# A sixteen-expert mixture that computes only the chosen tokens, in blocks of 128 rows, with its choice made in the stage before

## The chip, the cores and the metric

One NeuronCore of a Trainium2 chip runs the whole program. The metric is the device time of one execution in microseconds (us). Fewer is better. The engines are TensorE (PE, with its weight loads PEld), VectorE (DVE), ScalarE (ACT), GpSimd (POOL) and SyncE (SP), each with its own queue of instructions, in order, synchronised by semaphores.

## The reference

Two decoder layers act on x[16, 128, 256] in float32. Each layer is attention, cross attention and a feed-forward mixture, each followed by `x = layernorm(x + part(x))`. The change is in the last mixture (layer 1: 16 experts, 4 chosen for each token, and one shared expert):

```python
scores = sigmoid(x @ gate_w.T)                       # [2048, 16]
_, topk_idx = top_k(scores + expert_bias, 4)
topk_w = take(scores, topk_idx); topk_w /= sum(topk_w)
combine = zeros(2048, 16).at[row, topk_idx].set(topk_w)
ffn(x, wg, wu, wd) = silu(x @ wg.T) * (x @ wu.T) @ wd.T    # 256 -> 128 -> 256
routed = sum over e of combine[:, e] * ffn(x, w_gate[e], w_up[e], w_down[e])
y = routed + ffn(x, shared weights)
```

Of the 2048 x 16 pairs of token and expert, 2048 x 4 = 8192 have a weight other than zero. The layer-0 mixture (64 experts, 6 chosen, at most 48 tokens for one expert) is touched in small things only.

## The kernel before, in words

The token tensor is 16 rows (here "row" is a tile of 128 tokens x 256). The program is a chain of stages with a barrier of all engines after each (`end_layer`), and internal DRAM tensors `rows[n]` between them:

- `front` (tiles A_, B_, C_; 0 to about 440 us): layer-0 attention, cross attention and the choice for the 64 experts. It is written out without a loop (`run_slots`), the order of steps being the list `order`. The choice is made for groups of rows by `choose(k, g)` on DVE: scores, best groups, best experts, one-hot tensors (L541), their sum (L547), picked weights and places (L559 to L577), `spot` (L581), on ACT the multiplication of `spot` by token numbers (step "weigh", L803), on PE 6 matmuls a row into a table (step "table", L957).
- `experts` (D_), `conv_attention` (F_): up to about 1200 us. F gathers rows of the layer-0 mixture by indirect DMA on POOL (L1501) and adds them up on DVE (L1568).
- `latent_attention` (G_; 1205 to 1568 us): cross attention with a latent cache. It is a pipeline of three stages over the 16 rows: `run_rows(engine, order, step, 3)` calls the steps of `order`, each with its lag, and each engine walks through the same list; most of it is a hardware loop over pairs of rows. The weights of the last mixture are loaded beside it in 16 parts (step "raw", SP) and split into a high and a low half (step "split": L117 and L120 on DVE, L125 on ACT). Its output row z is stored to `rows[3]` (L1801).
- `mixture` (H_; 1569 us to the end): a row is loaded, transposed (L2195), split in halves; the logits are made (L2202) and the choice follows on DVE (L2312 to L2327). Then, for 4 groups of 4 experts and the shared one, gate and up products (L2214: 3 matmuls of half precision parts for each product, 512 columns), silu on ACT (L2262), multiplication by the routing weight on POOL (L2281) and by up on DVE (L2339), 4 transposes (L2222), and the down products (L2232: 3 matmuls of 256 columns for each expert). Every expert is computed for every token; the weight is zero where it was not chosen. Norm and store end a row.

`Weights.start` issues loads on ACT's queue (L69). `Event`/`Tally` are counters kept in semaphores, `Chain`/`Sequence` add a semaphore wait after each DVE instruction of a chain.

Of the kernel before, what the change touches and what calls it, by code (L numbers as in the profile page):

```python
# [15 lines left out]
P = 128  # L16
# [234 lines left out]
E_MOE, TOPK, CAP = 64, 6, 48  # L251
F_MOE = 96
# [4 lines left out]
def front(nc, sems, const, x_in, wq, wk, wv, wo, ctx_in, wqT, wkT, wvT, bq, bk, bv, cross_mask,  # L257
          gate_w, bias_rows, token_at, slot_of, weight_of, ahead, x_out):
# [21 lines left out]
    with ExitStack() as ctx:  # L280
# [153 lines left out]
        def _(sp):  # L434
# [25 lines left out]
            sp.wait_ge(z_stored, 16 * NB)  # L460

        @block.vector
        def _(dve):
            link = Sequence(dve, s_dve)
            dve.memset(v_tok[:, :, :, HD:HC], 1.0).then_inc(s_ones, 1)
            dve.memset(eps[:, :], EPS).then_inc(s_ones, 1)
            link(dve.memset(earlier[:, RB, :], 0.0))

# [14 lines left out]
            def choose(k, g):  # L483
# [45 lines left out]
                if k == 4:  # L529
                    apart(dve, const)  # L530
                    for n in range(R4):
                        ins = dve.max(etop[:, n, :], masked[:, n, :])
                    link(ins)
                    apart(dve, const)
                    for n in range(R4):
                        ins = dve.max_index(eidx[:, n, :], etop[:, n, :], masked[:, n, :])
                    link(ins)
                    link(dve.tensor_copy(eidx_f[:, 0:R4, :], eidx[:, 0:R4, :]))
                if k == 5:
                    tabled.wait(dve, g - 1)  # L540
# [34 lines left out]
                if k == 11:  # L575
# [4 lines left out]
                    tabled.wait(dve, g - 1)  # L580
                    dve.tensor_tensor(spot[:, 0:R4, :, :],  # L581
                                      const["iota"][:, 0:CAP].unsqueeze(1).unsqueeze(1).to_broadcast(RP),
# [8 lines left out]
                if k == 12:  # L591
                    tabled.wait(dve, g)
                    if g == 0:
                        ins = dve.tensor_copy(table[:, :], p_c[0:E_MOE, 0:CAP])
                    else:
                        ins = dve.tensor_tensor(table[:, :], table[:, :], p_c[0:E_MOE, 0:CAP], ALU.add)
# [88 lines left out]
            dve.tensor_scalar(table[:, :], table[:, :], 1.0, 0.0, ALU.subtract, ALU.max).then_inc(table_read.sem, 1)  # L685
# [38 lines left out]
        def _(act):  # L724
            act.wait_ge(s_ones, 2)

            def step(name, k, b):
# [70 lines left out]
                if name == "weigh":  # L798
                    for g in weigh_at[b]:
                        spots_ready.wait(act, g)  # L800
                        first, rows = GROUP_ROWS[g]
                        for n in range(rows):
                            ins = act.activation(spot[:, n, :, :], spot[:, n, :, :], ACT.Copy,  # L803
                                                 scale=const["token"][:, first + n:first + n + 1])
                        ins.then_inc(weighed.sem, 1)
                if name == "turnC":
# [3 lines left out]
                       .then_inc(xT_out.sem, 1)  # L810
                if name == "logits":
# [9 lines left out]
        def _(pe):  # L821
# [6 lines left out]
            def step(name, k, b):  # L828
# [121 lines left out]
                if name == "table":  # L950
                    for g in table_at[b]:
# [4 lines left out]
                        for n, j in pairs:  # L956
                            ins = pe.matmul(p_c[0:E_MOE, 0:CAP], onehot[:, n, j, :], spot[:, n, j, :],  # L957
# [714 lines left out]
def latent_attention(nc, sems, const, x_in, ctxT_in, weights, ahead, x_out):  # L1672
# [14 lines left out]
    with ExitStack() as ctx:  # L1687
# [44 lines left out]
        z = sb("z", [P, 2, D])  # L1732
# [13 lines left out]
        z_stored = [sems("G_z_stored0"), sems("G_z_stored1")]  # L1746
# [14 lines left out]
        spare = wo[:, 6:, :].rearrange("p h n -> p (h n)")  # L1761
        raw_size = 2 * ahead.high.shape[1] * ahead.cols

        def in_spare(name, shape):
            if name == "raw_weights":
                return spare[:, 0:raw_size].rearrange("p (a q n) -> p a q n", a=2, q=shape[2])
            return spare[:, raw_size:raw_size + raw_size // 2].rearrange("p (q n) -> p q n", q=shape[1])

        ahead.begin_split(sems, in_spare)
        order = [  # L1770
            (2, "mask", 0), (3, "out", 3), (2, "score", 0), (3, "norm", 0), (1, "turn_x", 0),
            (2, "softmax", 0), (3, "scale", 0), (1, "latent", 0), (2, "score", 1), (2, "softmax", 1),
            (2, "normalise", 0), (1, "project", 0), (1, "project", 1), (2, "score", 2), (2, "turn_p", 0),
            (2, "normalise", 1), (1, "turn", 0), (2, "score", 3), (2, "mix", 0), (1, "turn_k", 0),
            (2, "softmax", 2), (2, "softmax", 3), (2, "turn_p", 1), (2, "out", 0), (2, "mix", 1),
            (2, "normalise", 2), (1, "project", 2), (1, "turn", 1), (2, "normalise", 3), (2, "turn_p", 2),
            (2, "out", 1), (2, "mix", 2), (1, "project", 3), (2, "turn_p", 3), (1, "turn", 2), (2, "out", 2),
            (2, "mix", 3), (1, "split", 0), (1, "turn", 3),
            (1, "raw", 0)]
# [4 lines left out]
        def _(sp):  # L1784
            credit_transfers(sp, z_stored)

            def step(name, k, b, par, half):
                if name == "raw":
# [734 lines left out]
```

## Time and profile before

| | us |
|---|---|
| median of 3 runs | 1922.43 |
| lowest and highest | 1920.88, 1927.54 |
| the profiled execution | 1919.25 |
| its span, first to last instruction | 1917.5 |
| busy in the span: PE, DVE, ACT, POOL | 1647.3, 1080.8, 833.2, 581.6 |
| mean granted TensorE clock (1 is full) | 0.933 |
| DMA moved | 85.99 MB |

The span is cut into stages by the tile prefixes A to H. A busy time is the union of an engine's instructions; matmul ends are modelled, so the distance between the starts of two groups of matmuls says more on PE's pace than their durations.

### The profile page before, as it was taken

How to read it: one execution, taken by the hardware profiler on the slowest of the kernel's cores; microseconds unless marked ns; L12 is line 12 of the kernel's file. 1: busy time of each engine (PE TensorE's matmuls, PEld its weight loads, DVE VectorE, ACT ScalarE, POOL GpSimd, SP SyncE). 2: the span in 40 equal slices, each digit the busy share in tenths (PEclk: the TensorE clock that was granted, in tenths of full speed). 3: DMA queues.
4: the chain of work that ended last, by engine and by line, in shares of the span. 5: the costliest groups of instructions: out<-in, count | busy, mean ns of one | idle time of the engine just before them, and what ended most of it. 6: DMA issues, size and time to landing. Idle time of an engine off the chain costs nothing. (4 is left out here: it accounts for less than half of the span.)

```text
span 1917.5 us, 34955 instructions
## 1 busy us (share of the span) xinstructions
PE 1647.3 (86%) x10260; PEld 1319.3 (69%) x10260; DVE 1080.8 (56%) x2920; ACT 833.2 (43%) x2581; POOL 581.6 (30%) x676
## 2 busy tenths in 40 slices
PE   3988888735846999999999998799999979999998
PEld 1776666523425888788788887466666658888887
DVE  3357667673435654554465453266666646666665
ACT  2676657312312544444444443355565642222222
POOL 0010001005443554455355432133333322222221
PEclk9799889756977999999999999799999989999999
DMA  3011111006835112112211110111111100000000
GB/s 112 22 54 52 43 42 53 14 4 170 238 89 121 23 27 35 30 23 34 30 28 23 20 51 6 41 41 41 57 39 39 54 20 15 19 16 16 25 16 11
DMA packets 77700, 85.99 MB, mean 45 GB/s; under 512 B 17153, under 2 KB 64545, under 8 KB 77569
## 3 DMA queue, kind: packets, MB, share of 16 engines
q1 hardware_dynamic: 59680, 60.03, 10.8%
q0 software_dynamic: 7680, 19.41, 6.6%
q10 hardware_dynamic: 10208, 4.95, 1.1%
q8 instruction: 65, 1.06, 0.2%
q14 instruction: 67, 0.54, 0.1%
HBM read 72.82 MB, written 11.53 MB: 44 GB/s over the span
## 5 line engine op out<-in xcount | busy, mean ns | idle before, releaser
L1513 POOL TENSOR_TENSOR F_rot<-F_r_cos,F_r_sin 128x512 f32<-128x512 f32 x96 | 123.3, 1289 | 79.5 <-DVE F_r_sin L1609 79.5
L2267 ACT ACTIVATE H_hT_high<-H_h_masked 128x512 fp32r<-128x512 f32 (+1 forms) x80 | 45.5, 568 | 204.7 <-DVE H_h_masked L2345 200.2
L1370 PE MATMUL F_p_proj<-F_high,F_x_high 128*128 128x512 f32 x256 | 115.6, 452 | 20.1 <-ACT F_x_high L1457 11.6
L2281 POOL TENSOR_TENSOR H_gated<-H_gate,H_weight 128x512 f32<-128x512 f32 x64 | 67.4, 1054 | 193.2 <-ACT H_gate L2262 186.6
L1427 PE MATMUL F_p_y<-F_wo,F_oT 128*128 128x256 f32 x512 | 122.1, 382 | 0.2 <-ACT F_oT L1486 0.2
L1480 ACT ACTIVATE F_probs<-F_p_s,F_nmax 128x128 f32<-128x128 f32 x256 | 90.6, 368 | 38.9 <-DVE F_nmax L1614 38.7
L1501 POOL DMA_INDIRECT G_wo<-slot_y,F_rows_at x96 | 93.4, 973 | 43.4 <-issue 26.5
L1427 PEld LDWEIGHTS F_p_y<-F_wo,F_oT 128*128 128x128 f32 x512 | 94.2, 192 | 11.6 <-ACT F_oT L1486 0.5
L1370 PE MATMUL F_p_proj<-F_high,F_x_low 128*128 128x512 f32 x256 | 102.2, 399 | 0.0
L1370 PE MATMUL F_p_proj<-F_low,F_x_high 128*128 128x512 f32 x256 | 102.0, 398 | 0.0
L1961 ACT ACTIVATE G_probs<-G_p_s,G_nmax 128x128 f32<-128x128 f32 x256 | 90.4, 381 | 26.4 <-DVE G_nmax L2043 26.4
L1985 POOL TENSOR_TENSOR G_pn<-G_probs,G_rinv 128x512 f32<-128x512 f32 x64 | 66.5, 1040 | 111.6 <-DVE G_rinv L2048 111.6
L1623 DVE COPY F_pT<-F_p_t 128x512 f32<-128x512 f32 x64 | 44.0, 687 | 87.4 <-PE F_p_t L1410 87.4
L1606 DVE TENSOR_TENSOR F_r_cos<-F_p_proj,F_rope 128x512 f32<-128x512 f32 x96 | 65.5, 682 | 40.2 <-PE F_p_proj L1370 40.2
L2339 DVE TENSOR_TENSOR H_h<-H_p_u,H_gated 128x512 f32<-128x512 f32 x64 | 44.3, 692 | 73.2 <-POOL H_gated L2281 71.5
L1518 POOL TENSOR_TENSOR F_pn<-F_probs,F_rinv 128x512 f32<-128x512 f32 x64 | 69.5, 1087 | 49.6 <-DVE F_rinv L1619 49.5
L2232 PE MATMUL H_p_y<-H_high,H_hT_high 128*128 128x256 f32 x272 | 80.6, 296 | 0.0
L756 ACT ACTIVATE A_probs<-A_p_score,A_nmax 128x128 f32<-128x128 f32 x256 | 73.9, 396 | 15.0 <-DVE A_nmax L618 15.0
L881 PEld LDWEIGHTS A_p_o<-A_v_tok,A_pT 128*128 128x128 f32 x512 | 69.8, 208 | 10.2 <-ACT A_pT L762 9.0
L2232 PE MATMUL H_p_y<-H_low,H_hT_high 128*128 128x256 f32 x272 | 75.7, 278 | 0.0
L2232 PE MATMUL H_p_y<-H_high,H_hT_low 128*128 128x256 f32 x272 | 75.6, 278 | 0.0
L1370 PEld LDWEIGHTS F_p_proj<-F_high,F_x_high 128*128 128x128 f32 x256 | 49.4, 193 | 36.9 <-ACT F_x_high L1457 12.2
(355 smaller groups left out, 4739.0 us busy)
## 6 DMA issues: line engine op xcount, KB each, us to landing
D_w_gu<-L_w_gate_up SPq DMA_DIRECT2D x32, 384.0 KB, 5.2
G_wo<-L_w_experts SPq DMA_DIRECT2D x16, 408.0 KB, 3.5
D_w_d<-L_w_down SPq DMA_DIRECT2D x32, 192.0 KB, 6.5
D_raw_weights<-L_w_pack SPq DMA_DIRECT2D x16, 256.0 KB, 6.1
slot_y<-D_ys POOLq DMA_DIRECT2D x32, 96.0 KB, 5.2
A_xs<-x SPq DMA_DIRECT2D x16, 128.0 KB, 2.3
B_zs<-ctx SPq DMA_DIRECT2D x16, 128.0 KB, 2.2
rows<-B_z SPq DMA_DIRECT2D x16, 128.0 KB, 1.8
```

The lines of the kernel that those rows point to most:

```text
L756: ins = act.activation(probs[:, k, g, :], bank(k)[:, g * P:(g + 1) * P], ACT.Exp, bias=nmax[:, k, g:g + 1])
L881: ins = pe.matmul(p_o[:, h * HC:(h + 1) * HC], pT[:, k % 2, g * P:(g + 1) * P], v_tok[:, two, h, :], start=True, stop=True)
L1370: ins = pe.matmul(p_proj[k % 2][:, :], x[:, t, :], w[:, t, k * U:(k + 1) * U], start=(n == 0), stop=(n == len(halves) - 1))
L1427: ins = pe.matmul(p_y[:, 0:D], oT[:, k % 2, j * P:(j + 1) * P], wo[:, h, :], start=(h == 0), stop=(h == NH - 1))
L1480: ins = act.activation(probs[:, k % 2, s], p_s[k % 2][:, s], ACT.Exp, bias=nmax[:, k % 2, j:j + 1], accum_out=sums[:, k % 2, j:j + 1])
L1501: pool.indirect_dma_start(out=rows[:, par % 2, j, :], out_offset=None, in_=slot_y, in_offset=bass.IndirectOffsetOnAxis(rows_at[:, par % 2, ...
L1513: pool.tensor_tensor(rot[:, k % 2, :], r_cos[:, k % 2, :], r_sin[:, k % 2, :], ALU.add)\
L1518: pool.tensor_tensor(pn[:, k % 2, :].rearrange("p (j t) -> p j t", j=4), probs[:, k % 2, :].rearrange("p (j t) -> p j t", j=4), rinv[:, k ...
L1961: ins = act.activation(probs[:, k % 2, s], p_s[k % 2][:, s], ACT.Exp, bias=nmax[:, k % 2, j:j + 1], accum_out=sums[:, k % 2, j:j + 1])
L1985: pool.tensor_tensor(pn[:, k % 2, :].rearrange("p (j t) -> p j t", j=4), probs[:, k % 2, :].rearrange("p (j t) -> p j t", j=4), rinv[:, k ...
L2232: ins = pe.matmul(p_y[:, 0:D], h_half[:, k % 2, j * P:(j + 1) * P], w[:, e, :], start=(e == 0 and w is wd_high and h_half is hT_high), sto ...
L2281: pool.tensor_tensor(gated[:, k % 2, :].rearrange("p (e f) -> p e f", e=4), gate[:, k % 2, :].rearrange("p (e f) -> p e f", e=4), weight[: ...
```

## The change

1. **The choice moves into the stage before.** `latent_attention` gets a fourth pipeline stage and is written out in full (`peel=NB // 2`, no hardware loop). For each row: PE transposes z (turn_z), makes logits and counts; ACT copies and applies tanh; DVE makes the choice (route) and the address of each of the 4 copies of a token (place). The steps "raw" and "split", the stores of z and `rows[3]` as an input are gone; the weights are loaded as they are, a part a row.
2. **Scatter.** POOL writes each row of z four times, by indirect DMA, into `mix_x`: 304 blocks of 128 tokens (39.8 MB), each expert having its own slots, rows 0 to 11 (part A) apart from rows 12 to 15 (part B). The scatters of rows 14 and 15 are issued in the next stage.
3. **Clearing.** `front` writes zeros over all of `mix_x`, with 38 DMAs of 1 MB on ACT's queue, three for each of rows 0 to 12.
4. **Tables.** DVE makes for each part a table of blocks (which block to load, whose expert it is): 63 entries for A, 31 for B, constant numbers that hold for any choice; pieces for A run at the end of G, those for B in H.
5. **The new mixture**: 110 turns (63 blocks of A, then 31 of B mixed with 12 shared rows, then 4 shared rows). SP and PE read the block number and the expert from the table into a register each turn. A turn is 2 transposes, 2 float32 matmuls of 256 columns, silu, a product, 1 transpose, 1 float32 matmul of 256 columns and a copy, in a pipeline of four slots. Outputs are stored in DRAM; for each row POOL gathers its 4 outputs, DVE adds them with their weights, norm and store follow.
6. **In front**: one-hot tensors, places and `spot` are bf16; the sum over six one-hots is 3 additions; the table's matmuls are bf16 with 96 columns in place of float32 with 48; ACT's weigh writes two halves of a token number.

```diff
 # front
+        onehot = sb("C_onehot", [P, RB, TOPK, E_MOE], BF16)
+        spot = sb("C_spot", [P, RB, TOPK, CAP], BF16)
...
                 if k == 6:
-                        dve.tensor_reduce(chosen[:, 0:R4, :], onehot[...].rearrange("p r k e -> p r e k"), AX.X, ALU.add)
+                        link(dve.tensor_tensor(pairs3[:, 0:R4, :, :], onehot[:, 0:R4, 0:TOPK // 2, :],
+                                               onehot[:, 0:R4, TOPK // 2:TOPK, :], ALU.add))
+                        link(dve.tensor_tensor(chosen[:, 0:R4, :], pairs3[:, 0:R4, 0, :], pairs3[:, 0:R4, 1, :], ALU.add))
+                        dve.tensor_tensor(chosen[:, 0:R4, :], chosen[:, 0:R4, :], pairs3[:, 0:R4, 2, :], ALU.add)
...
                 if name == "turnC":
+                    for n in range(3 * b, min(3 * b + 3, CLEARS)):
+                        part = to_clear[n * CLEAR * P:(n + 1) * CLEAR * P].rearrange("(c p) n -> p c n", p=P)
+                        act.dma_start(part, zeros[:, :].unsqueeze(1).to_broadcast([P, CLEAR, D])).then_inc(s_cleared, 16)
...
-                            ins = pe.matmul(p_c[0:E_MOE, 0:CAP], onehot[:, n, j, :], spot[:, n, j, :],
+                            ins = pe.matmul(p_c[0:E_MOE, 0:2 * CAP], onehot[:, n, j, :],
+                                            token[:, n, j, :, :].rearrange("p a c -> p (a c)"),
 # latent_attention: order
+            (2, "softmax", 0), (3, "scale", 0), (1, "latent", 0), (2, "score", 1), (4, "count", 0), (3, "turn_z", 0),
+            (2, "softmax", 1), (2, "normalise", 0), (1, "project", 0), (1, "project", 1),
+            (3, "logits", 0), (2, "score", 2), (2, "turn_p", 0),
+            (2, "normalise", 1), (4, "place", 0), (1, "turn", 0), (4, "scatter", 0), (2, "score", 3), (2, "mix", 0),
...
                 if name == "out":
                     if k == 0:
                         pe.wait_ge(y_ready.sem, y_ready.at(b - 1, 1))
+                        pe.wait_ge(tanh_ready.sem, tanh_ready.at(b - 1, 1))
+                        pe.wait_ge(places_ready.sem, places_ready.at(b - 2, 1))
...
+                if name == "scatter" and b < NB - LATE_SCATTERS:
+                    pool.indirect_dma_start(
+                        out=routing.x_of, out_offset=bass.IndirectOffsetOnAxis(routing.at[:, b, k:k + 1], 0),
+                        in_=z[:, b, :], in_offset=None).then_inc(s_scattered, 16)
 # mixture, PE
+            def gate_up(i):
+                xT_out.wait(pe, i)
+                h_ready.wait(pe, i - 2)
+                for t in range(KD):
+                    ins = pe.matmul(p_gu[i % 2][:, 0:2 * F].rearrange("p (m f) -> p m f", m=2), xT[:, i % 2, t, :],
+                                    w_gu[:, :, t, bass.ds(expert[i] * F, F)], start=(t == 0), stop=(t == KD - 1))
+            def load_expert(i):
+                expert[i] = E_MIX if kind == "shared" else pe.value_load(table[0:1, 1, j:j + 1], min_val=0, max_val=E_MIX)
+            for i in range(N + 3):
+                for lag, part in ((0, turn), (1, gate_up), (2, turn_h), (3, down)):
+                    if 0 <= i - lag < N:
+                        part(i - lag)
+                    if lag == 1 and i + 1 < N:
+                        load_expert(i + 1)
 # mixture, POOL
+            for n in range(NB):
+                if n in PART_STARTS:
+                    for m in range(YB):
+                        pool.wait_ge(y_stored[m], 16 * len(range(m, blocks, YB)))
+                summed.wait(pool, n - RB4)
+                for k in range(K_MIX):
+                    pool.indirect_dma_start(out=rows[:, n % RB4, k, :], out_offset=None, in_=routing.y_of[n // A_ROWS],
+                                            in_offset=bass.IndirectOffsetOnAxis(routing.at_y[:, n, k:k + 1], 0))
+                if n >= 1:
+                    var_ready.wait(pool, n - 1)
+                    pool.tensor_tensor(mv[:, 3:4], mv[:, 2:3], const["minus_half"][:, :], ALU.pow)
```

On SP the new mixture keeps six blocks loaded ahead (`XB = 6`), and DVE combines one of rows 0 to 11 every three or four turns of part B.

## Rows read from the trace of the kernel before

**Rows 1.** The page, part 4: the chain that ended last, by line
```profile
PE H_p_g L2214 5%; PE H_p_u L2214 4%; PE H_p_y L2232 4%; PE H_p_t L2222 1%; POOL H_gated L2281 0%; PE H_p_l L2202 0%; PE H_p_a L2195 0%; DVE H_h_masked L2345 0%; DMA H_xs<-rows 0%; ACT H_gate L2262 0%; DVE H_h L2339 0%; DVE H_hT_low L2349 0%; DVE H_tidx_f L2318 0%; POOL H_mv L2287 0%; POOLq L2090 0%
```

**Rows 2.** Busy us by stretch: PE, PEld, DVE, ACT, POOL, clock, DMA share, GB/s
```profile
0.00:384.00 384.00, 294.17 (x2183) 230.43 (x2184) 230.60 (x698) 220.79 (x624) 30.32 (x98) 0.89 0.17 49
384.00:441.00 57.00, 18.39 (x123) 14.50 (x121) 37.51 (x138) 6.73 (x18) 0.74 (x2) 0.56 0.01 3
...
1240.00:1540.00 300.00, 286.36 (x1718) 199.87 (x1717) 193.06 (x545) 178.31 (x728) 109.04 (x131) 1.00 0.15 43
...
1700.00:1800.00 100.00, 100.00 (x642) 89.52 (x640) 65.79 (x165) 28.57 (x63) 23.92 (x25) 1.00 0.06 20
```

**Rows 3.** The chain in order of time, its first piece: start us, us, what
```profile
1569.20 2.05 DMA H_xs<-rows
```

**Rows 4.** Tiles G_z and H_z: min/median/max ns, first and last start us
```profile
L2064 DVE TENSOR_SCALAR G_z<-G_y,G_mv x16: 403/410/415, 1257.0 to 1565.8; 128x256 f32<-128x256 f32 x16
...
L2362 DVE TENSOR_SCALAR H_z<-H_y,H_mv x16: 404/410/1096, 1606.3 to 1913.7; 128x256 f32<-128x256 f32 x16
```

**Rows 5.** Timeline of PE: start us, us, what (float32 matmuls, transposes, logits)
```profile
1169.44 1.89 PE L1427 MATMUL F_p_y<-F_wo,F_oT 128*128 128x256 f32 x8
1171.17 1.05 PE L1390 MATMUL F_p_a<-F_v_raw,F_band 128*128 128x128 f32 x8
...
1585.75 0.60 PE L2222 MATMUL H_p_t<-const_ident,H_h 128*128 128x128 f32 x4
1586.18 0.52 PE L2202 MATMUL H_p_l<-H_gw,H_xT 128*128 128x16 f32 x4
1586.55 0.48 PE L2214 MATMUL H_p_g<-H_high,H_x_high 128*128 128x512 f32 x1
```

**Rows 6.** Groups by line and form: count, busy us, mean ns, idle before
```profile
L2248 ACT ACTIVATE H_xT<-H_p_a 128x256 f32<-128x256 f32 x16 | 6.2, 385 | 23.7 <-DVE H_x_low L2307 23.7
...
L2262 ACT ACTIVATE H_gate<-H_p_g 128x128 f32<-128x128 f32 x16 | 4.1, 259 | 0.0
...
L2339 DVE TENSOR_TENSOR H_h<-H_p_u,H_gate 128x128 f32<-128x128 f32 x16 | 4.7, 292 | 2.4 <-PE H_p_u L2214 0.4
...
L120 DVE TENSOR_TENSOR H_low<-G_wo 128x816 f32 x14 | 14.1, 1009 | 2.1
```

**Rows 7.** Line 110: a register operation on SP, ns
```profile
L110 SPq FUSED_REGOPS  x14: 37/37/37, 1258.1 to 1529.4; - x14
```

**Rows 8.** DMA issues: KB each, median us to landing of a stored row
```profile
rows<-G_z SPq DMA_DIRECT2D x16, 128.0 KB, 1.7
```

**Rows 9.** Timeline of POOL: one gather of F
```profile
1060.57 0.95 POOL L1501 DMA_INDIRECT G_wo<-slot_y,F_rows_at  x1 [0.30 <-issue]
```

**Rows 10.** Line 1501: all gathers of F, and their landing
```profile
L1501 POOL DMA_INDIRECT G_wo<-slot_y,F_rows_at x96: 942/947/1319, 555.2 to 1061.8; - x96
...
DMA to landing us min/median/max: 2.7/4.9/8.9
```

**Rows 11.** Lines 1568 and 1524: DVE adds a gathered row; POOL's power
```profile
L1568 DVE SCALAR_TENSOR_TENSOR F_acc<-G_wo,weight_of,F_acc x80: 467/484/1381, 564.9 to 1102.8; 128x256 f32<-128x256 f32 x80
...
L1524 POOL TENSOR_TENSOR F_mv<-F_mv,const_minus_half x16: 547/566/567, 658.1 to 1195.5; 128x1 f32<-128x1 f32 x16
```

**Rows 12.** Tile G_pn: who waited for it (us in all, times)
```profile
  PEld G_p_t L1887: 5.9, 18
```

**Rows 13.** Timeline of ACT: the first DMA issues of ten in F, and what follows
```profile
604.52 0.38 ACTq L69 DMA_DIRECT2D G_uqT<-L1x_uqT  x1
604.93 3.47 ACTq L69 DMA_DIRECT2D G_ukT<-L1x_ukT  x1
...
617.90 0.42 ACT L1457 ACTIVATE F_x_high<-F_x_masked 128x256 fp32r<-128x256 f32 x1 [12.80 <-issue]
```

**Rows 14.** Timeline of the front's tail: a table's matmuls, a sum of one-hots
```profile
402.48 4.81 PE L957 MATMUL C_p_c<-C_spot,C_onehot 128*64 128x48 f32 x48 [0.36 <-issue]
...
408.32 1.45 DVE L547 TENSOR_REDUCE C_chosen<-C_onehot 128x128 bf16<-128x768 f32 x1
```

More of the change, by code:

```diff
@@ new lines, in mixture, with add_part @@
+def mixture(nc, sems, const, weights, routing, x_out):
+    F = P
+    XB, YB, RB4 = 6, 4, 4
+    AHEAD = 6
+    turns, turn_of_block, turn_of_row = [], {}, {}
+    def add_part(first, count, rows):
+        done = 0
+        for n in range(count):
+            if n * len(rows) >= done * count and done < len(rows):
+                turn_of_row[rows[done]] = len(turns)
+                turns.append(("shared", rows[done]))
+                done += 1
+            turn_of_block[first + n] = len(turns)
+            turns.append(("block", first + n))
+    add_part(0, A_BLOCKS, ())
+    B_START = len(turns)
+    add_part(A_BLOCKS, B_BLOCKS, range(A_ROWS))
+    for n in range(A_ROWS, NB):
+        turn_of_row[n] = len(turns)
+        turns.append(("shared", n))
+    N = len(turns)
+    combine_at = {B_START + 9 + (10 * n + 2) // 3: n for n in range(A_ROWS) if B_START + 9 + (10 * n + 2) // 3 < N}
+    COMBINED = len(combine_at)
@@ new lines, in store, with store_out @@
+            def store(j):
+                y_out.wait(sp, turn_of_block[j])
+                part, n = int(j >= A_BLOCKS), j % A_BLOCKS
+                sp.dma_start(routing.y_of[part][n * P:(n + 1) * P], ys[:, j % YB, :]).then_inc(y_stored[j % YB], 16)
+            def store_out(n):
+                zo_ready.wait(sp, n)
+                sp.dma_start(row(x_out, n), zo[:, n % 2, :]).then_inc(out_stored[n % 2], 16)
+            for j in range(XB):
+                load(j)
+            for i in range(N + 3):
+                if i < N and turns[i][0] == "block" and turns[i][1] + XB < A_BLOCKS + B_BLOCKS:
+                    load(turns[i][1] + XB)
+                if i >= 3 and turns[i - 3][0] == "block":
+                    store(turns[i - 3][1])
+                if i - 1 in combine_at:
+                    store_out(combine_at[i - 1])
@@ L2237, in _, with turn @@
-            run_rows(pe, order, step, 3)
+            weights.wait_all(pe)
+            expert = {}
+            def turn(i):
+                kind, j = turns[i]
+                xT_out.wait(pe, i - 2)
+                if kind == "block":
+                    pe.wait_ge(x_loaded[j % XB], 16 * (j // XB + 1))
+                    src = xs[:, j % XB, :]
+                else:
+                    src = z[:, j, :]
+                for t in range(KD):
+                    ins = pe.transpose(p_x[i % 2][:, t * P:(t + 1) * P], src[:, t * P:(t + 1) * P], const["ident"][:, :])
+                ins.then_inc(x_turned.sem, 1)
@@ new lines, in gate_up, with turn_h @@
+            def gate_up(i):
+                gu_full.wait(act, i)
+                h_ready.wait(act, i - 2)
+                act.activation(gate[:, i % 2, :], p_gu[i % 2][:, 0:F], ACT.Silu).then_inc(gate_ready.sem, 1)
+            def turn_h(i):
+                h_turned.wait(act, i)
+                y_full.wait(act, i - 2)
+                act.activation(hT[:, i % 2, :], p_h[i % 2][:, 0:P], ACT.Copy).then_inc(hT_out.sem, 1)
+            for i in range(N + 3):
+                for lag, part in ((0, turn), (1, gate_up), (2, turn_h)):
+                    if 0 <= i - lag < N:
+                        part(i - lag)
@@ L2368, in load_constants @@
+            for n in range(COMBINED, NB):
+                combine(n, 0)
+                combine(n, 1)
+                scale(n)
 def load_constants(nc, ctx, sems, f32, bf16):
```

723 lines of the change are left out of this document (415 added, 308 removed).

## The prediction

> **What bounds the kernel now.** I read four views in this order. The chain that ended last: from 1569 us to the end it is PE's matmuls of the mixture, L2214 and L2232 [rows 1]. The busy times by stretch: in the mixture PE is busy 100 of 100 us at the full clock (2.4 GHz), DVE 66, ACT 29, POOL 24; in the latent stage PE is busy 286 of 300 us at the full clock, DVE 193, ACT 178, POOL 109. In the front's main part PE is busy 77% at a mean clock of 0.89, and in its tail (384 to 441 us) DVE works alone [rows 2]. The tiles z: a row takes (1913.7 - 1606.3) / 15 = 20.5 us in the mixture and (1565.8 - 1257.0) / 15 = 20.6 us in the latent stage [rows 4]. The mixture as a whole is 1917.5 - 1569.2 = 348.3 us [rows 3]. So both last stages are bound by PE, and each us that PE loses or gains there counts 16 times, or once for each turn.
>
> **The new mixture, a turn.** PE's array: four float32 matmuls of 256 columns (8 records) took 1171.17 - 1169.44 = 1.73 us, 0.43 each; four transposes took 0.43 us, 0.11 each [rows 5]. A turn has three of each: 3 x 0.43 + 3 x 0.11 = 1.62 us. ACT does a copy of 256 columns (0.385), silu (0.259) and a copy of 128 (about the same): 0.90. DVE does a product (0.292) and a copy of 256 columns (some 0.42): 0.71 [rows 6]. Neither is near 1.62, and each waits for work of the slot before, so the pipeline of four slots covers them. PE's own queue is the nearer limit: a transpose needs 128 columns (0.053 us at 2.4 GHz), yet they come every 0.11 us, so a pair of load and matmul costs some 0.11 us to issue. A turn has nine pairs (transposes 3, matmuls 6 records): 1.0 us. Six register operations at 0.037 [rows 7] add 0.2. Then comes a new thing, the read of the expert number from SBUF into a register, behind which the rest of PE's queue stands (turn_h and down of older blocks). No row shows one. Its price lies between a register operation, 0.04 us [rows 7], and a whole DMA to memory, 1.7 us [rows 8]. I take 0.5, nearer to the former, as no descriptors and no 128 rows are moved. Queue: 1.0 + 0.2 + 0.5 = 1.7 us, beside 1.62 of the array. Since the two don't overlap perfectly and every group of a turn has a wait of its own, I take T = 2.0 us a turn; the ends are 1.65 and 1.2 + 1.7 = 2.9, with waits 3.0.
>
> The Trainium skill, "Runtime: NRT & Kernel Launch", Instruction fetch mechanics, gives about 200 ns for loading one register from HBM. No run here shows it; with it the queue would need 1.4 us and T would fall to the array's 1.7 to 1.8, some 25 us less than I forecast.
>
> **The whole mixture.** First load to first transpose 2.3 us [rows 3]. The last block is turn 105 of 0 to 109 and its down product ends slot 108: 109 x 2.0 = 218. Copy and store of its output: 0.4 + 1.7 + 0.4 = 2.5 [rows 8]. Then the last four rows wait for part B's last block. A gather occupies POOL 0.95 + 0.30 = 1.25 us [rows 9], four make 5.0; the last lands 2.7 to 4.9 us after its issue [rows 10], I take 3.1. DVE adds four rows at 0.48 and makes statistics, 3.2 in all; POOL's power 0.6 [rows 11], scaling 0.4, store 1.8. POOL issues the gathers of row n + 2 only after the power of row n. So: row 12 landed at 8.1, its statistics at 11.3; row 14 issued 11.9 to 16.9; row 13 is ready at 16.7, row 15 issued 17.5 to 22.5, landed 25.6, added 28.8, stored 31.6. Sum: 2.3 + 218 + 2.5 + 31.6 = 254.4. Against 348.3 it saves **94 us**. Within part B the same chain binds rows n and n + 2 to two gather intervals (6.7 turns): one slot and 3.2 for the sum, 0.6, 5.0, 3.1 make 13.9 us, or 2.08 a turn. So the gathers are just hidden there; with a landing of 4.9 us part B would take 43 x 0.35 = 15 us more. SP's queue (a load with its register read, a store: two issues a turn) and the second table's DVE operations have room: DVE would be busy 0.71 of 2.0 plus some 60 us for 16 rows of sums.
>
> **The latent stage.** Removed: two DVE operations a row (1.0 and some 0.8 us [rows 6]), one of ACT, the z stores; none held PE. Added on PE: two transposes 0.22, logits 1586.55 - 1586.18 = 0.37 [rows 5], two or three bf16 counts, at least 0.09 each, together 0.26: 0.85 us a row, 13.6 in all, on the bound engine. Added on DVE: 13 operations of 0.17 to 0.23, about 2.4 us, against 1.8 removed. They stand in DVE's queue ahead of the copies and maxima that PE waits for, with waits for tanh and count; and PE's first out step now also waits for tanh and for places. I take 0.4 us of new stall a row, 6 us. POOL gets four scatters of 1.25 us a row; POOL is busy 109 of 300 us [rows 2] and PE's loads waited only 5.9 us for its G_pn in the whole stage [rows 12], so the cover is thin but there. The last row adds its choice after its z: transposes, logits, tanh, ten small DVE operations, count and place, some 7 us, against a store that it saves (1.7): 5. Together **+25 us**. Ends: +10 (PE alone, some hidden), and 16 x (0.85 + 5.0) = +94 if every scatter held PE. I stay near the first, since the scatters are spread over the row.
>
> **The front.** In the tail, the table of group 2 took 4.8 us for 24 matmuls in 48 records [rows 14]; in bf16 they are 24 pairs at 0.09 or more, 2.2: -2.6; the last group's half of that, -1.6. The sum of one-hots, 1.45 us [rows 14], becomes three short additions, some 0.8, twice in the tail: -1.3. So the tail gives -5.5. Two earlier tables would give PE 2 x 2.6 = 5 more. Against it: 38 DMAs of 1 MB on ACT. The first issue of a series cost 0.38 us and the next 3.47, when the queue was full; behind ten of them ACT stood 12.8 us [rows 13]. Three of them with 1024 pieces each at 0.38 make 1.2 us a row beside an ACT that is busy 221 of 384 us: I charge half on the path, 13 x 0.5 = 6. Upper end: the second and third wait for a full queue at 1.75 (half of 3.47, having half its pieces), 13 x 3.9 = 50. Together **-5 us**, ends -15 and +45. The 39.8 MB themselves are 104 GB/s over the 384 us, where 49 are moved now [rows 2]; rows are loaded ahead by more than a row's time, so this stays hidden unless the queue fills.
>
> **Sum.** 1919.25 - 94 + 25 - 5 = 1845. The profiled execution lies 3.2 us below the median, so **1848 us**.
>
> **Rivals.** (A) PE's queue sets the turn: the register read costs 1.1 us, T = 2.5, 109 x 0.5 = 54 more: 1902. For it: nothing in the profile has the cost, and PE must read 94 times; against it: the array holds one us of gate-up work just ahead of the read. (B) The slower side, the same read at its upper end: T = 3.0 gives 109 more, 1957. It decides from 1848 + 109 (T - 2) = 1922, T = 2.7, a read of 1.3 us or more. (C) The clearing fills ACT's queue in front: +45, 1893. For it the 3.47 us, against it that only three are issued a row. (D) Gaps in each turn lower PE's clock: at 77% busy the front had 0.89, at 32% 0.56, at 95% and more 1.00 [rows 2]; a turn with 1.62 of 2.0 busy could get 0.9, array and turn up by 0.2: +20, 1868. The Trainium skill, "TensorE: Matmul & The Clock Gate", HAM oscillation, says that short idle stretches between groups of matmuls can make the clock alternate; the front's 0.89 agrees, and the rule speaks against this change. (E) Reads nearly free and stalls hidden: T = 1.75, 1820.
>
> **Chances.** Forecast (1830 to 1862) 0.45, A 0.18, B 0.10, C 0.10, D 0.10, E 0.07. Less than 0.3% either way (5.8 us) can't be told from no change. All but B are faster: faster 0.88, within 0.02 (the edge of B), slower 0.10. The range leaves out B and the far half of E: 1810 to 1908.
>
> **What would show it.** Right: H_ stage near 254 us, starts of gate-up matmuls 2.0 us apart, clock near 1.0 in part A, a last store some 31 us after the last block's store, latent row 21.8 us, tail of front 5 us shorter. Wrong on the turn: spacing of 2.5 or more with "issue" ahead of PE's loads (A, B), or a clock below 0.95 with spacing 2.2 (D). Wrong on G: PE idle for POOL's G_pn or DVE's copies by over 1 us a row. Wrong on the front: ACTq issues of 1.7 us or more at the clears, and PE waiting for ACT (C).

## The result, and the profile after

The changed kernel takes **1901.21 us** (median of 7 runs, 1892.67 to 1906.24) against 1920.88 us of the kernel before in the same comparison (7 runs, 1914.92 to 1927.54): ratio **0.9906, 95% interval 0.988 to 0.9932**. It is faster, by 20 us where 74 were forecast (the sum of its terms). The profiled run took 1896.76 us with a span of 1894.9; its stages below are set against the profiled run of before (span 1917.5).

| stage, by tiles | before | after | moved | forecast |
|---|---|---|---|---|
| start to last B_z (front, its main part) | 399.4 | 471.1 | +71.7 | about 0 |
| last B_z to last F_z (front's tail, experts, conv stage) | 796.6 | 791.7 | -4.9 | -5.5 |
| last F_z to first load of the mixture (latent stage) | 373.2 | 402.9 | +29.7 | +25 |
| first load to the end (mixture) | 348.3 | 229.2 | -119.1 | -94 |

The sum is -22.6, the difference of the spans. The mixture gave 25 us more than forecast; the front lost 72 us where it was to lose nothing. These are the tiles that bound the stages of the kernel after: its rows of B_z, F_z and R_z (G_z's place), the first and last start in us at the end of each line, and the loads of the mixture (G_z and H_z of before: [rows 4]).

```profile
L697 DVE TENSOR_SCALAR B_z<-B_y,B_mv x16: 379/382/414, 78.5 to 471.1; 128x256 f32<-128x256 f32 x16
L1664 DVE TENSOR_SCALAR F_z<-F_y,F_mv x16: 405/412/414, 728.5 to 1262.8; 128x256 f32<-128x256 f32 x16
L2186 DVE TENSOR_SCALAR R_z<-G_y,G_mv x16: 404/412/414, 1321.3 to 1655.3; 128x256 f32<-128x256 f32 x16
L2397 SPq DMA_DIRECT2D H_xs<-mix_x x94: 332/333/798, 1665.8 to 1836.9; - x94
```

The same tile of B in the kernel before:

```profile
L678 DVE TENSOR_SCALAR B_z<-B_y,B_mv x16: 380/382/412, 87.0 to 399.4; 128x256 f32<-128x256 f32 x16
```

A row of the front's main part went from (399.4 - 87.0) / 15 = 20.8 us to (471.1 - 78.5) / 15 = 26.2.

Busy us by stretch, after (columns as in [rows 2]): the front's main part, the latent stage, and the mixture's part A and part B.

```profile
100.00:400.00 300.00, 237.27 (x1469) 187.21 (x1468) 149.12 (x468) 153.49 (x439) 21.38 (x66) 0.72 0.46 152
...
1310.00:1610.00 300.00, 280.37 (x1731) 198.03 (x1730) 214.66 (x657) 166.03 (x695) 150.40 (x170) 1.00 0.19 59
1700.00:1750.00 50.00, 50.00 (x276) 41.91 (x276) 28.54 (x88) 25.23 (x91) 0.00 (x0) 1.00 0.51 161
...
1800.00:1850.00 50.00, 46.89 (x241) 36.24 (x241) 40.29 (x121) 23.25 (x81) 36.41 (x41) 1.00 0.69 197
```

The first of these stretches in the kernel before:

```profile
100.00:400.00 300.00, 237.38 (x1786) 186.59 (x1785) 204.50 (x649) 182.04 (x520) 27.24 (x83) 0.87 0.14 41
```

In 100 to 400 us PE looks as busy as before (237 us in both) and yet does less: 1469 matmul records against 1786, at a granted clock of 0.72 against 0.87. A busy share alone hides this loss; the clock column beside it doesn't.

The end of the span has changed its nature too. The chain that ended last, by line, after (before: [rows 1]): POOL's gathers now stand level with PE's matmuls.

```profile
POOL H_rows L2440 3%; PE H_p_gu L2471 3%; PE H_p_y L2483 1%; PE H_p_x L2464 1%; POOL H_mv L2445 0%; PE H_p_h L2478 0%; DMA H_xs<-mix_x 0%; DMA mix_y<-H_ys 0%; DVE H_acc L2563 0%; SPq L2396 0%; SPq L2397 0%; DVE H_shared L2539 0%; POOLq L2339 0%; DVE H_h L2532 0%; DVE H_zo L2579 0%
```

**Where the front's time goes.** The timeline of ACT, after, around one row's clears (start us, us, what):

```profile
164.45 1.01 ACTq L838 DMA_DIRECT2D mix_x<-C_zeros  x2
164.91 0.48 ACT L834 ACTIVATE C_xT<-C_p_c 128x256 f32<-128x256 f32 x1
165.49 3.78 ACTq L838 DMA_DIRECT2D mix_x<-C_zeros  x1
169.37 0.47 ACT L794 ACTIVATE B_q<-B_p_b,B_bq_s 128x256 f32<-128x256 f32 x1 [3.98 <-issue]
```

The first two clears go in at 0.38 and 0.60 us (merged here, 1.01 in all), the third stands for 3.78, and ACT's next work with it. C_ex, which PE needs, is queued behind B_q and B_k. PE in the same row:

```profile
165.45 0.66 PE L975 MATMUL C_p_c<-C_gw,C_xT 128*128 128x64 f32 x4 [0.18 <-ACT C_xT L834]
170.38 1.22 PE L939 MATMUL C_p_c<-B_wv,B_zs 128*128 128x128 f32 x4 [4.27 <-ACT C_ex L843]
```

And the granted clock in that row, in stretches of 3 us (columns as in [rows 2], the clock third from the end):

```profile
162.00:165.00 3.00, 2.86 (x23) 2.43 (x22) 0.79 (x2) 3.00 (x11) 0.45 (x1) 1.00 0.42 128
165.00:168.00 3.00, 0.93 (x6) 0.52 (x4) 0.00 (x0) 0.39 (x2) 0.00 (x0) 1.00 0.95 271
168.00:171.00 3.00, 0.62 (x3) 0.63 (x4) 0.00 (x0) 0.95 (x3) 0.00 (x0) 0.53 1.09 386
171.00:174.00 3.00, 3.00 (x11) 2.49 (x11) 0.23 (x1) 0.38 (x1) 0.00 (x0) 0.50 1.09 386
...
180.00:183.00 3.00, 3.00 (x16) 2.77 (x15) 0.61 (x3) 2.94 (x10) 0.00 (x0) 0.50 0.00 0
183.00:186.00 3.00, 3.00 (x12) 2.12 (x12) 2.65 (x9) 1.01 (x4) 0.19 (x1) 0.62 0.00 0
186.00:189.00 3.00, 1.86 (x18) 1.53 (x17) 1.61 (x4) 2.08 (x6) 0.74 (x2) 1.00 0.00 0
```

PE idles 4.27 us, and the clock falls within that wait. PE then works at the lower level (0.50, 1.2 GHz) until about 185 us, with full busy figures; at 186 it is back at 2.4 GHz. Read in stretches of 1 us, the clock stays low for some 17 us like this in nine of the 13 rows with clears, all of the first six among them; three rows show shorter falls, 10 us together in each, and the last none. ACT shows 13 waits for "issue" in the stretch 60 to 440 us, 41.2 us in all, one for each row with clears.

### The profile page after: what moved, and what is told of

Same layout as the page of the kernel before. It is cut to its first block and busy times, and to the rows that moved or that the text cites. A ratio compares the mean times of both kernels' runs of the same rounds, so it can differ in the third digit from the quotient of the medians.

```text
span 1894.9 us, 32410 instructions
## 1 busy us (share of the span) xinstructions
PE 1545.9 (82%) x9138; PEld 1209.7 (64%) x9138; DVE 1036.2 (55%) x2998; ACT 830.8 (44%) x2724; POOL 642.8 (34%) x740
## 5 line engine op out<-in xcount | busy, mean ns | idle before, releaser
L2471 PE MATMUL H_p_gu<-H_w,H_xT 128*128 (+1 forms) x440 | 114.9, 384 | 0.0
L2440 POOL DMA_INDIRECT H_rows<-mix_y,R_at_y x64 | 62.7, 980 | 126.3 <-DMA mix_y<-H_ys 105.4
L909 PEld LDWEIGHTS A_p_o<-A_v_tok,A_pT 128*128 128x128 f32 x512 | 81.8, 238 | 8.3 <-ACT A_pT L783 5.3
L909 PE MATMUL A_p_o<-A_v_tok,A_pT 128*128 128x17 f32 x512 | 80.1, 292 | 2.4 <-ACT A_pT L783 2.1
L2471 PEld LDWEIGHTS H_p_gu<-H_w,H_xT 128*128 128x128 f32 x440 | 76.2, 193 | 6.0
L1964 PE MATMUL G_p_y<-G_w_out,G_wo 128*128 128x256 f32 x256 | 69.5, 394 | 0.6 <-ACT G_wo L2034 0.5
```

Source lines behind the costliest of these rows:

```text
L909: ins = pe.matmul(p_o[:, h * HC:(h + 1) * HC], pT[:, k % 2, g * P:(g + 1) * P], v_tok[:, two, h, :], start=True, stop=True)
L1964: ins = pe.matmul(p_y[:, 0:D], oT[:, k % 2, j * P:(j + 1) * P], w_out[:, n, :], start=(n == 0), stop=(n == NH // 2 - 1))
L2440: pool.indirect_dma_start(out=rows[:, n % RB4, k, :], out_offset=None, in_=routing.y_of[n // A_ROWS], in_offset=bass.IndirectOffsetOnAxis( ...
L2471: ins = pe.matmul(p_gu[i % 2][:, 0:2 * F].rearrange("p (m f) -> p m f", m=2), xT[:, i % 2, t, :], w_gu[:, :, t, bass.ds(expert[i] * F, F)] ...
```

## The experiments

All ratios are against the kernel before, run on the same chip; its medians were 1920.78 (e1 to e4), 1917.05 (e5 to e8), 1919.18 (e9 to e11) and 1917.45 us (e12).

| run | us | ratio, 95% interval | last B_z | last F_z |
|---|---|---|---|---|
| the changed kernel | 1901.21 | 0.9906 (0.988 to 0.9932) | 471.1 | 1262.8 |
| e1 clears on SP | 1892.12 | 0.9877 (0.9836 to 0.9918) | 465.4 | 1255.5 |
| e2 clears on POOL | 1853.18 | 0.9666 (0.9625 to 0.9706) | 429.8 | 1218.4 |
| e3 clears apart on ACT | 1825.78 | 0.9526 (0.9483 to 0.9568) | 397.9 | 1188.3 |
| e4 clears in the conv stage | 1826.02 | 0.9533 (0.9489 to 0.9576) | 396.8 | 1188.8 |
| e5 bf16 choice alone | 1908.43 | 0.9937 (0.99 to 0.9973) | 397.4 | 1188.8 |
| e6 fixed expert on PE | 1819.81 | 0.9499 (0.9471 to 0.9527) | 393.3 | 1185.0 |
| e7 no scatters in the latent stage | 1821.34 | 0.948 (0.9448 to 0.9513) | 398.0 | 1188.6 |
| e8 13 rows in part A | 1828.22 | 0.9511 (0.9469 to 0.9553) | 396.2 | 1187.4 |
| e9 clears together, 2 KB pieces | 1878.62 | 0.9797 (0.9753 to 0.9841) | 450.9 | 1243.2 |
| e10 two clears and one | 1824.29 | 0.9523 (0.9482 to 0.9564) | 398.7 | 1190.5 |
| e11 clears apart, 2 KB pieces | 1824.03 | 0.9515 (0.9478 to 0.9552) | 393.9 | 1182.2 |
| e12 array kept busy in the stall | 1873.13 | 0.977 (0.9732 to 0.9809) | 446.1 | 1234.3 |

The tiles come from one profiled execution of each. Kernels with the same front and no stall (e3, e4, e6, e7, e8) have their last B_z between 393.3 and 398.0, so a difference of 4 us there says nothing.

**Which queue, which place (e1 to e4).** Each moves the clears out of L836 to L838. e1 to e3 keep the 38 DMAs of 1 MB; e4 writes the same bytes in 16 DMAs of 2.4 MB.

```diff
 turnC on ACT:
-  for n in range(3 * b, min(3 * b + 3, CLEARS)): act.dma_start(part, zeros...)
e1: +  the same three on SP, behind the store of zB
e2: +  the same three on POOL, behind its power for B
e3: +  one at a time on ACT: behind the xT copy, behind the xqT copy, behind the last softmax
e4: +  one of 19 blocks a row on SP in the conv stage, behind the store of F_z
```

> The 38 clearing DMAs go from ACT's queue to SP's, at the same step and of the same size. Theory 1 (ACT's queue stands 3.5 to 4 us a row behind the third clearing DMA, and PE's clock falls with the gaps): the front's row falls from 27.7 us to about 23, the last B_z from 471 to about 400 us, the clock in 100 to 400 us from 0.72 to 0.9, time about 1835 us. Rival 2 (the 39.8 MB themselves crowd out loads or instruction fetches in the front): the row stays near 27 us, time about 1900. Rival 3 (the bf16 edits of the choice slow the front): also about 1900.

> The clearing DMAs are issued by POOL after its power for row b. POOL is idle for most of the front. Theory 1: as with SP, about 1835 us, unless making the descriptors holds POOL so long that the small scale operations of the front wait: then 1 to 3 us a row more, up to 1880. Rival 2 and rival 3: about 1900.

> The same 38 DMAs on ACT's queue, but one at each of three steps of a row (after the first transposed copy, after the last exponentials, after the transposed z), so that none meets a full queue. Theory 1: each issue costs 0.4 to 0.6 us, ACT stands 1.5 us a row instead of 4 to 5, time about 1850 to 1860 us. Rival 2: unchanged bytes, about 1900. Rival 3: about 1900.

> The clearing moves out of the front to SP's queue in the conv attention stage: one DMA of 2.4 MB a row (19 blocks), after the store of z. Theory 1 and rival 2 both give a front without loss: last B_z near 392 us (before 399, less some 7 us for the shorter tail). Rival 3: it stays at 471. In the conv stage, which is bound by PE with DMA engines 20% busy, theory 1 expects no loss (SP has nothing urgent): 1828 us. Rival 2 expects the stage's gathers and loads to suffer, 1840 or more.

e3 has the queue and the bytes of the changed kernel and is 75 us faster. Its clears, by line (min/median/max ns on ACT's queue):

```profile
L757 ACTq DMA_DIRECT2D mix_x<-C_zeros x13: 378/378/448, 29.5 to 260.8; - x13
L845 ACTq DMA_DIRECT2D mix_x<-C_zeros x13: 378/378/379, 89.8 to 335.7; - x13
L786 ACTq DMA_DIRECT2D mix_x<-C_zeros x12: 378/379/411, 47.7 to 269.1; - x12
```

So neither the traffic nor ACT's queue as such is the loss, but three issues in a row. e4, with no clears in the front at all, is no faster than e3: 39.8 MB beside the front cost nothing that shows when they are issued apart. e1 missed its number: on SP the third clear stands nearly as long (up to 3.31 us), and now the loads of x stand behind the clears (DVE's wait in 60 to 440 us: us in all, times, longest):

```profile
DVE A_amax L627 <- DMA A_xs<-x: 62.6, 12, 6.6
```

That answers one sentence of the prediction, "rows are loaded ahead by more than a row's time". They are not, in the kernel before either: there a load of x and the first work on it stand 6.7 us apart, where a row takes 20.8.

```profile
158.68 1.23 SPq L441 DMA_DIRECT2D A_xs<-x  x1
```
```profile
165.38 0.41 DVE L605 TENSOR_REDUCE A_amax<-A_xs 128x1 f32<-128x256 f32 x1
```

e2 lies between: POOL issues each clear at 0.89 us without a stall, but the transfers still come in threes, and the front is 32 us longer than e3's. Part of it is the same wait, though the clears are on another queue: a load of x lands after 9.3 us (median, 2.6 in e3), and DVE waits for it ten times; e3 has no such wait.

```profile
DVE A_amax L624 <- DMA A_xs<-x: 23.3, 10, 3.7
```

The clock in 100 to 400 us is 0.82 in e2 and 0.85 in e3. How the rest of the 32 us divides is not settled.

**What fills the queue (e9 to e11).** e9 leaves the three together and doubles the piece; e10 takes one of the three away.

```diff
e9:  -zeros = sb("C_zeros", [P, D]);      part = ... "(c p) n -> p c n"
     +zeros = sb("C_zeros", [P, 2 * D]);  part = ... "(p a c) n -> p a (c n)", c=2
e10: -range(3 * b, 3 * b + 3) behind the xT copy
     +range(3 * b, 3 * b + 2) behind the xT copy, the third behind the xqT copy
e11: e3 with e9's pieces
```

> The changed kernel itself, its three clears a row still issued together on ACT behind the copy of xT, but each in pieces of 2 KB (512 of them) in place of 1 KB (1024): same queue, same place, same bytes. Theory 1: the queue is full by the number of pieces it holds, 2048 went in at 0.38 and 0.60 us and the third 1024 had to wait 3.8 us; three times 512 go in at once, no issue over 0.7 us, last B_z at 398 to 402, in all 1826 to 1830. Rival: what the queue waits for is bytes moved (3 MB a row): the third issue still takes 3 us or more, last B_z at 455 or later, 1885 to 1900.

> The changed kernel with two clears behind the copy of xT and the third behind ACT's copy of xqT, some 10 us later in the row; pieces of 1 KB. Theory 1: two fit the queue (0.38 and 0.60 us), the one alone goes in at 0.38: no stall, last B_z at 398 to 403, 1826 to 1831. Rival: every bunch of clears disturbs the row in proportion, by what it takes from other transfers: two thirds of the stall stay, last B_z at 440 to 450, 1870 to 1880.

> e3_clear_spread_on_act with pieces of 2 KB. Theory 1: with the clears spread nothing in front waits for them, so fewer pieces bring nothing: last B_z 396 to 399, 1822 to 1829. Rival: what is left of the clears' traffic still slows the loads beside it, and half the pieces bring 3 us or more: last B_z 395 or earlier, 1815 to 1821.

e10 came out as theory 1 has it: no clear takes over 1.18 us to issue there. e9 fell between the theories: half the pieces halve the stall, they don't end it. ACT in e9:

```profile
156.10 2.14 ACTq L838 DMA_DIRECT2D mix_x<-C_zeros  x2
158.34 0.47 ACT L794 ACTIVATE B_q<-B_p_b,B_bq_s 128x256 f32<-128x256 f32 x1 [1.88 <-issue]
```

So the plain count of pieces as the queue's size is refuted; piece size matters and three MB at once are still too much. And a stall of 1.9 us in place of 4.0 in this row (25.7 in place of 41.2 us over all 13) won back only 20 of the 73 us of last B_z. PE in e9 waits 2.18 us for C_ex, in e10 0.46:

```profile
159.35 1.01 PE L939 MATMUL C_p_c<-B_wv,B_zs 128*128 128x128 f32 x3 [2.18 <-ACT C_ex L843]
```
```profile
161.57 0.71 PE L942 MATMUL C_p_c<-B_wv,B_zs 128*128 128x128 f32 x4 [0.46 <-ACT C_ex L846]
```

and behind it the clock goes the way it went in the changed kernel. One stretch of e9, and the same stretch of e10:

```profile
162.00:165.00 3.00, 3.00 (x13) 2.28 (x12) 2.05 (x7) 1.05 (x5) 0.20 (x1) 0.50 1.04 391
```
```profile
162.00:165.00 3.00, 3.00 (x24) 2.20 (x22) 2.20 (x17) 1.20 (x4) 0.19 (x1) 1.00 1.05 368
```

Both are 100% busy; one runs 13 matmul records, the other 24. That pointed to the clock as the carrier of a good part of the loss, which e12 tests. Not each such wait has this effect: in e9 the waits that end at 112 and 159 us (2.4 and 2.2 us) have 17 us of the lower clock behind them, those at 92, 138 and 186 us (2.2 to 2.4 us) none or 3 us. e11 met theory 1 in its total; its last B_z of 393.9 is the rival's mark, but e6's front, which is e3's own code, has 393.3, so it decides nothing.

**Stall or clock (e12).** The stall is left, PE is given work to do in it:

```diff
 if name == "vB":
+    if 1 <= b <= 13:
+        pT_out.wait(pe, b + 1, 3)
+        for _ in range(18):
+            pe.matmul(p_t[:, :], const["ident_bf"][:, :], const["causal4_bf"][:, :], start=True, stop=True)
     ex_ready.wait(pe, b - 1)
```

> The changed kernel itself, clears and ACT's stall untouched; in the 13 rows that have clears PE multiplies 18 times 128x512 bf16 constants into a PSUM tile that is free at that moment (about 0.22 us each, 4.0 us in all) just ahead of its wait for C_ex, where it stood idle for 4.27 us. This is added work that nothing reads. Theory 1: most of the loss is the clock, which the trace shows at 0.50 for some 14 to 17 us behind each such idle wait; with the array busy it stays near 1.0 and a row takes 18.6 us (e10) plus the stall's 4.0, 22.6 in place of 27.3: last B_z at 410 to 425, in all 1840 to 1857. Rival: the loss is the stall of ACT and the bunched transfers themselves: rows stay 27 us or longer, 1898 to 1912.

```profile
152.39 3.83 PE L938 MATMUL A_p_t<-const_causal_bf,const_ident_bf 128*128 128x512 bf16 x17
156.06 0.61 PE L944 MATMUL C_p_c<-B_wv,B_zs 128*128 128x128 f32 x4
```

With 13 x 4 us of useless matmuls added, the kernel is 28 us *faster* (0.977 against 0.9906, intervals apart), and its last B_z is 25 us earlier. The first rows show it cleanly. These are the four row steps from the first B_z to the fifth, in the changed kernel, in e12 and in e3:

```profile
78.50:189.20 110.70, 89.63 (x526) 70.99 (x526) 37.75 (x106) 54.20 (x157) 7.82 (x24) 0.69 0.45 150
```
```profile
84.40:168.60 84.20, 76.49 (x591) 56.34 (x598) 37.75 (x105) 53.98 (x157) 7.80 (x24) 1.00 0.60 197
```
```profile
86.80:157.50 70.70, 62.22 (x526) 49.53 (x525) 37.69 (x105) 53.88 (x157) 7.81 (x24) 1.00 0.69 235
```

The work is the same (526 matmul records, 591 with the fill). A row takes 27.7, 21.0 and 17.7 us. So of the 10.0 us that a row loses here, 6.6 come back when the clock is held at 1.00 with ACT's stall still there, and 3.4 remain for the stall with the fill in it: two thirds of the loss are the clock.

Later rows give no such split. e12's fill stands ahead of the wait for C_ex in L939, but in three rows another product waits first, and the 18 matmuls then come behind the wait, as added work at a clock partly low:

```profile
224.60 0.37 PE L1001 MATMUL C_p_c<-C_chosen,const_before_bf 128*128 128x256 bf16 x1 [3.84 <-ACT C_ex L843]
...
225.41 5.89 PE L938 MATMUL A_p_t<-const_causal_bf,const_ident_bf 128*128 128x512 bf16 x17 [0.22 <-issue]
```

Theory 1's range also rested on a slip: it added the 4.0 us to an early row of e10 (18.6 us), while e10's mean row is 20.9. Added to that, 13 x 4.0 us put the last B_z at 451, near the 446.1 measured. Over the whole front e12's clock (0.91 in 100 to 400 us) is above e3's (0.85), and yet its last B_z is 48 us behind e3's. So of the 73 us, at least 25 are shown to be the clock's; the other 48 are the stall, the fill where it only costs, or both, and how they divide is open.

**The front's other edit (e5).** The kernel before with only the bf16 choice.

```diff
-onehot = sb("C_onehot", [P, RB, TOPK, E_MOE])            # and picked, place6, spot; one reduce for chosen
+onehot = sb("C_onehot", [P, RB, TOPK, E_MOE], BF16)      # three short additions; token and halves tiles
```

> The kernel before with only the front's bf16 choice (one-hots, their sum, the table of chosen tokens); no clearing, the old mixture. Theory 1: this edit is worth what the front gained with the clears out of the way (last F_z 1196.0 before, 1188.3 and 1188.8 in the two kernels without the stall): 1920.8 - 7.5 = 1913, last F_z at 1188 to 1189. Rival: the edit is worth nothing and the 7.7 us came from elsewhere (the end of the conv stage, the removed split of weights): 1920 to 1921.

Last F_z at 1188.8, as expected (1196.0 before). The median went further than 1913; the interval of its ratio, 0.99 to 0.9973, holds the -7.5 us. A table of 24 pairs, which took 4.81 us for 48 records [rows 14], takes 2.10 here:

```profile
400.53 2.10 PE L976 MATMUL C_p_c<-C_token,C_onehot 128*64 128x96 bf16 x24 [0.36 <-issue]
```

**The register read (e6).** e3 with a number known at build time on PE; the choice of weights by the table is left out.

```diff
-expert[i] = E_MIX if kind == "shared" else pe.value_load(table[0:1, 1, j:j + 1], ...)
+expert[i] = E_MIX if kind == "shared" else j % E_MIX
```

> e3_clear_spread_on_act, but PE takes a fixed expert per block (block number modulo 16) in place of the number read from the table in SBUF, so the choice of weights by the table is left out; all loads, shapes and counts are the same. Theory 1: the register read costs nothing, since a turn in part A already takes 1.63 us, the array's own 1.62: 1822 to 1829, spacing of turns 1.63 in part A and 1.9 in part B. Rival: the read is hidden only where PE never waits, and costs 0.2 to 0.5 us in each of part B's 47 turns: 1802 to 1816, spacing in part B 1.65.

The total lies between the theories, but 3.3 us of it are the front, where the two programs are the same. By tiles, from the first gate-up matmul to the first gather (part A) e6 takes 1704.2 - 1592.4 = 111.8 and e3 1708.9 - 1597.2 = 111.7 us; from there to the last gate-up matmul (part B) 75.5 against 78.5. Part A shows no cost of the read. Neither does part B: the same stretch in the other kernels that have the read and 12 rows in part A takes 74.9 us (e10) to 78.5 (e3), the changed kernel 76.7, and e6's 75.5 lies among them. The intervals of e3 and e6 overlap too.

```profile
L2478 PE MATMUL H_p_gu<-H_w,H_xT x440: 379/379/631, 1592.4 to 1779.7; 128*128 128x256 f32 x147
...
L2447 POOL DMA_INDIRECT H_rows<-mix_y,R_at_y x64: 942/960/1152, 1704.2 to 1803.1; - x64
```

**The scatters (e7).**

```diff
 if name == "scatter" and b < NB - LATE_SCATTERS:
     pool.wait_ge(places_ready.sem, places_ready.at(b, 1))
-    pool.indirect_dma_start(out=routing.x_of, ...)
```

> e3_clear_spread_on_act, but POOL issues none of the 56 scatters of the latent stage (it still waits for the places); the blocks of the first 14 rows hold zeros. From the last F_z to the first load of the mixture e3 took 405.0 us. Theory 1: POOL's 4 x 1.0 us a row stand beside PE, and what the stage lost is PE's own added work and DVE's longer queue: 402 to 405 us, in all 1823 to 1826. Rival: the scatters hold up POOL's normalised probabilities (PE's wait for G_pn rose from 6.5 to 18.6 us in 350 us): 10 to 13 us less, 1813 to 1816.

From the last F_z to the first load: 1589.9 - 1188.6 = 401.3 us against 405.0. The other runs with the 56 scatters take 402.9 to 406.3 us there (e8 aside), so the scatters cost 1.6 to 5 us: near theory 1, and half of the rival or less.

**A shorter tail (e8).** `A_ROWS = 12` becomes 13.

> e3_clear_spread_on_act with 13 rows in part A in place of 12, so that three rows are gathered after the last block and not four. Theory 1: from the end of part A the bound is POOL's chain of 16 x 5.65 us (four gathers and a power each), which starts 4 turns (6.5 us) later and no longer stands 13 us for part B: last gather at 1806 in place of 1811, in all 1821. Rival: the tail counts from the last block alone: one row's 5.65 us less, 1820; or the table of part A is ready later than the first load wants it: 1827 or more.

```profile
L2447 POOL DMA_INDIRECT H_rows<-mix_y,R_at_y x64: 942/968/1172, 1718.6 to 1813.4; - x64
```

No gain: 1828.22, the last gather at 1813.4 and not at 1806. The latent stage became 2.6 us longer (first load at 1595.0; 407.6 against 405.0, the others up to 406.3), in the direction of the last rival, part A took 8.1 us more and not 6.5, and the 64 gathers ran 94.8 us, 5.9 a row and not 5.65. Theory 1's arithmetic of POOL's chain was too neat. e3, e4, e10 and e11 all beat both kernels, by 4.7 to 4.9% of the kernel before, and can't be told apart.

## Why the prediction was wrong, step by step

**The step that failed: the clears' price in the front.** The prediction charged "three of them with 1024 pieces each at 0.38", half on the path, 0.5 us a row and 6 in all; its upper end was 50. Measured is 73 us against e3, 5.6 us for each of 13 rows, and 10.0 in the first four. The row that warned was in hand: the second issue of a series took 3.47 us [rows 13]. It was taken for the upper end, and in the likely case three were held to fit; two do. The second half of the error is what the upper end left out. It priced ACT's standing and stopped there. The clock was weighed for the new mixture alone (rival D), while the front, the stage with gaps and a clock of 0.89 [rows 2], was the one where a new wait of PE could take it away. Rival C, "the clearing fills ACT's queue", was the right mechanism with too low a chance (0.10) and too low a price (45 us). Its total, 1893, comes near the 1901 measured only because the mixture gave 25 us more than forecast; and rival A's 1902 meets it by coincidence, since its dear register read is not there (e6).

The Trainium skill, "TensorE: Matmul & The Clock Gate", HAM oscillation, describes work in bursts parted by waits, each burst starting at the slower clock. The changed kernel's first six rows agree: PE waits 3.5 to 4.3 us in each, and from within the wait on the clock is 0.50 for some 17 us, most of them with PE at work. The prediction had set this rule against the turns of the mixture, where it did not apply: PE is busy 50.00 of 50 us there, at 1.00.

**The turn.** Forecast 2.0 us, measured at the array's own sum, 1.62. In part A the gate-up matmuls start 1.63 us apart; PE, after:

```profile
1720.99 1.03 PE L2471 MATMUL H_p_gu<-H_w,H_xT 128*128 x4
1721.86 0.27 PE L2478 MATMUL H_p_h<-const_ident,H_h 128*128 128x128 f32 x1
1721.96 0.60 PE L2483 MATMUL H_p_y<-H_w,H_hT 128*128 x2
1722.40 0.38 PE L2464 MATMUL H_p_x<-const_ident,H_xs 128*128 128x128 f32 x2
1722.62 1.03 PE L2471 MATMUL H_p_gu<-H_w,H_xT 128*128 x4
```

The sum over [rows 5] was right, and the 0.4 us put on top, for PE's queue with a register read of 0.5 in it and "since the two don't overlap perfectly", had no row behind it. From the first transpose to the last block's output copied it is 1856.6 - 1667.9 = 188.7 us and not 218.4, a mean of 1.73 a turn with part B. Rivals A and B needed a dear read; e6 shows no cost of it.

**The end.** From that copy to the end 38.3 us, forecast 33.7 (0.4 of the copy in the turns' term). The chain is the one described: four gathers and a power, 5.7 us a row. POOL, after:

```profile
1865.02 0.58 POOL L2445 TENSOR_TENSOR H_mv<-H_mv,const_minus_half 128x1 f32<-128x1 f32 x1
1865.78 0.98 POOL L2440 DMA_INDIRECT H_rows<-mix_y,R_at_y  x1 [0.17 <-issue]
...
1870.72 0.57 POOL L2445 TENSOR_TENSOR H_mv<-H_mv,const_minus_half 128x1 f32<-128x1 f32 x1
```

Turns -29.7, end +4.6, first load 2.1 for 2.3: the mixture's -119 in place of -94.

**The latent stage.** +29.7 for +25. It splits by tiles into -2.5 (to the first row's z), 15 x 1.68 = +25.2 (a row of 22.27 us against 20.59) and +7.0 behind the last row (10.4 against 3.4 us). PE's busy time a row rose by 20.81 - 19.65 = 1.16 us (busy share times row), where 0.85 was counted, and its idle time by 0.52, where 0.4 was taken. The waits that grew, PE after, in 1290 to 1640 us:

```profile
PEld G_p_o L1953 <- DVE G_wo L2175: 28.6, 45, 1.9
...
PEld G_p_t L1946 <- POOL G_pn L2052: 15.3, 29, 0.8
```

Before they were 15.9 and 5.9 over the whole stage (the second: [rows 12]). The far end of +94, "if every scatter held PE", was ruled out by e7: 1.6 to 5 us.

**The front's tail.** -4.9 for -5.5; right.

Put together: 1845 + 71.8 (front) + 4.7 (latent) - 25.2 (mixture) = 1896.5. Without the clears' stall the kernel takes e3's 1825.8, 22 below the forecast and below its range too: the error would then have been the turn.

## What to carry to other kernels

Here an engine that issued a third large DMA in a row was held (ACT and SP, not POOL), and everything behind it in its order was held too. Issue large DMAs one or two at a time, apart, keep urgent loads off a queue that is full of them, and read the longest issue time of the line and not the median. Price a new wait on TensorE twice, once for its length and once for the slower clock behind it, above all in a stage whose clock is already below 1.0. Where an array's own sum comes from rows, don't add a margin without a row for it. And before a small difference between two profiles is called a price, look how far the same stretch spreads in kernels that don't differ there.

## What the runs showed of the hardware

- Three 1 MB DMAs in 1 KB pieces issued in a row on ACT took 0.38, 0.60 and 3.78 us; on SP up to 3.31; in 2 KB pieces two of them together took 2.14. One at a time each took 0.38 (1 KB pieces) or 0.54 (2 KB pieces). On POOL each took 0.89 with no stall.
- Behind waits of PE of 3.5 to 4.3 us (the changed kernel's first six rows) the clock was 0.50 for some 17 us each time, some 15 of them with PE busy; behind waits of 2.2 to 2.4 us (e9) sometimes 17 us, sometimes none or 3; behind one of 0.46 us (e10) it stayed at 1.00.
- 4 us of matmuls that nobody reads, in each of 13 rows, made the kernel 28 us faster; with them a row took 21.0 us at a clock of 1.00, without them 27.7 at 0.69.
- Loads of 128 KB on SP landed after 2.6 us (median) beside clears issued apart on ACT, after 9.3 beside clears in threes on POOL, and after 9.4 behind clears in threes on SP itself.
- A number read from SBUF into PE's registers, 94 times, had no cost that shows.
